# Image-row buffers of their own, 32 + 5 row stores and a new order of the last gates in a fused embedding, attention and expert kernel

### What is the reference?

```python
# 8 batches, 37 image rows (class row + 36 patches) and 128 text rows each, width 256
h = concat([tok(x), txt(x_txt, mask)], axis=1)          # (8, 165, 256)
h = h + attention(layernorm(h))                          # 16 heads, causal, rotary
z = layernorm(h)
idx = argmax(z @ Wg + bg, axis=-1)                       # one of 4 experts a row
y = einsum('bld,edf->belf', z, W1) + b1                  # d=256, f=1024
y = einsum('belf,efd->beld', gelu(y), W2) + b2
out = h + y[expert idx of the row]
```

### What was edited?

Each image tile gets a buffer of its own, and VectorE no longer waits for a store before it writes one. Each 37-row store becomes one of 32 and one of 5 rows. VectorE's gate of image tile 1 comes after `turned(7)` instead of before it. One weight half moves from batch 6 to batch 7 on ScalarE and GpSimd. The two position tables are loaded with 128 rows instead of 111.

```diff
+EVEN = 32
-        rows = [sb(f"rows{i}", [P, 2 * D], f32) for i in range(3)]
+        rows = [sb(f"rows{i}", [P, 2 * D], f32) for i in range(2 + IT)]
         w_halves = [(n, k) for n in range(2 * NE) for k in range(2)]
+        w_of = [w_halves[2 * t + 1:2 * t + 3] for t in range(B - 2)] + [w_halves[-3:-2], w_halves[-2:]]
-            sp.dma_start(base1[0:IPB * IMG, :], base_pos).then_inc(ld_pos, 16)
-            sp.dma_start(base2[0:IPB * IMG, :], base_add).then_inc(ld_pos, 16)
+            sp.dma_start(base1[:, :], base_pos).then_inc(ld_pos, 16)
+            sp.dma_start(base2[:, :], base_add).then_inc(ld_pos, 16)
             def keep_img(i):
                 n, m = img_rows(i)
                 sp.wait_ge(fin[1].sem, fin[1].at(i, "x"))
-                for j in range(n):
-                    sp.dma_start(tokrows[(IPB * i + j) * T:(IPB * i + j) * T + IMG, :],
-                                 rows[2][j * IMG:(j + 1) * IMG, :]).then_inc(store[2], 16)
+                for a, z in ((0, EVEN), (EVEN, IMG)):
+                    for j in range(n):
+                        at = (IPB * i + j) * T
+                        sp.dma_start(tokrows[at + a:at + z, :], rows[2 + i][j * IMG + a:j * IMG + z, :]).then_inc(store[2], 16)
@@ GpSimd, then ScalarE
-                for half in w_halves[2 * t + 1:2 * t + 3]:
+                for half in w_of[t]:
@@ GpSimd, before the gathers
-            pool.wait_ge(store[2], 16 * (Steps.LEAD + B))
+            pool.wait_ge(store[2], 16 * (Steps.LEAD + 2 * B))
@@ VectorE
             def residual_rows(r, u, buf, bk, kept, residual, m=P):
-                dve.wait_ge(store[buf], kept)
+                if kept is not None:
+                    dve.wait_ge(store[buf], kept)
             def image(i):
-                residual_rows(i, 1, 2, bK, 16 * (L + IPB * i), h_img[0:m, i, :], m)
-                statistics(i, 1, 2, m)
+                residual_rows(i, 1, 2 + i, bK, None, h_img[0:m, i, :], m)
+                statistics(i, 1, 2 + i, m)
+            def image_gate(i):
+                gate(i, 1, 2 + i, B + i, img_rows(i)[1])
             gate(6, 0, 0, 6)
-            gate(1, 1, 2, B + 1, img_rows(1)[1])
             turned(7)
+            image_gate(1)
             text(7)
             image(2)
             gate(7, 0, 1, 7)
-            gate(2, 1, 2, B + 2, img_rows(2)[1])
+            image_gate(2)
```

More of the change, by code:

```diff
@@ L900, in batch @@
                 if t == 7:
-                    gate(0, 1, 2, B, img_rows(0)[1])
+                    image_gate(0)
                 if t >= 1:
@@ L1522 @@
         "tok_tab": a["L0_txt_token_W"], "patches": blocks(pt), "w_patch": blocks(a["L0_tok_W"].T),
-        "base_pos": np.tile(pos, (IPB, 1)), "base_add": np.tile(add, (IPB, 1)), "pos_txt": a["L0_txt_pos_W"],
+        "base_pos": np.tile(pos, (IPB + 1, 1))[:P], "base_add": np.tile(add, (IPB + 1, 1))[:P], "pos_txt": a["L0_txt_pos_W"],
         "ids": a["x_txt"].T, "types": a["mask_BS_i1_0"].T, "w_small": w_small, "cols": cols,
```

### What did one profiled run look like?

The page is one execution under the profiler, slowest core; times in us unless marked ns, Lnnn a source line. Parts: engine busy times, 40 slices in busy tenths (PEclk is TensorE's granted clock), DMA queues, the critical chain, the costliest instruction groups (busy, mean ns, idle before and its releaser), DMA issues.

```text
span 329.8 us, 10254 instructions
## 1 busy us (share of the span) xinstructions
PE 230.0 (70%) x3897; PEld 181.0 (55%) x3897; DVE 201.2 (61%) x492; ACT 139.0 (42%) x294; POOL 107.6 (33%) x118
## 2 busy tenths in 40 slices
PE   0830076678989898999798503011899999999992
PEld 0520065356767676676566402000788888888882
DVE  1739865583858778786848547284356555655641
ACT  1009225618585858677648502000233424333340
POOL 5815927020523325160606121102222242233112
PEclk9995557999999999999979955755699999999999
DMA  5797000000303041313320101012212112112000
GB/s 165 220 338 313 0 0 2 0 5 2 129 4 130 5 161 21 144 27 138 84 111 5 49 13 42 17 49 66 66 35 64 50 47 90 50 50 75 33 9 1
DMA packets 7357, 23.16 MB, mean 70 GB/s; under 512 B 1602, under 2 KB 2082, under 8 KB 6036
## 3 DMA queue, kind: packets, MB, share of 16 engines
q1 hardware_dynamic: 5140, 16.48, 14.6%
q0 software_dynamic: 2176, 6.07, 6.0%
HBM read 18.49 MB, written 4.54 MB: 70 GB/s over the span
## 4 chain that ended last, share of the span: by engine, by line
PE 52%; DVE 24%; DMA 11%; issue 5%; ACT 3%; POOL 3%; POOLq 0%; SPq 0%; DVEq 0%; ACTq 0%
DMA tokrows<-rows 6%; PE banks L1366 6%; DVE mx_b L802 5%; PE banks L1380 5%; PE banks L1119 4%; PE banks L1136 4%; PE banks L1368 4%; PE banks L1367 4%; PE banks L1382 4%; PE banks L1381 4%; PE banks L1192 3%; DVE x L830 3%; DMA h_txt<-tok_tab,ids_sb 3%; PE banks L1255 3%; POOL h_txt L395 2%
## 5 line engine op out<-in xcount | busy, mean ns | idle before, releaser
L663 ACT ACTIVATE junk<-banks,col 128x128 f32<-128x128 f32 x112 | 32.0, 369 | 88.6 <-PE banks L1368 88.6
L1366 PE MATMUL banks<-probs,wh 128*128 128x128 f16 x224 | 47.1, 225 | 1.3 <-DVE probs L1015 1.2
L1368 PE MATMUL banks<-probs,wl 128*128 128x128 f16 x224 | 46.8, 223 | 0.0
L1367 PE MATMUL banks<-probs,wh 128*128 128x128 f16 x224 | 46.8, 224 | 0.0
L476 POOL TENSOR_TENSOR wl<-shared,wh 128x1024 f16<-128x1024 f32 x16 | 33.9, 2136 | 33.5 <-ACT wh L623 33.5
L506 POOL DMA_INDIRECT shared<-tokrows,from_rows x14 | 13.9, 993 | 62.8 <-DVE shared L1022 50.9
L1380 PE MATMUL banks<-wh,probs 128*128 x112 | 30.7, 274 | 0.7 <-DVE probs L1031 0.3
L1382 PE MATMUL banks<-wl,probs 128*128 x112 | 30.5, 272 | 0.0
L1381 PE MATMUL banks<-wh,probs 128*128 x112 | 30.5, 272 | 0.0
L802 DVE TENSOR_REDUCE mx_b<-banks 128x8 f32<-128x512 f32 (+2 forms) x24 | 26.7, 1140 | 4.6 <-PE banks L1146 4.6
L1366 PEld LDWEIGHTS banks<-probs,wh 128*128 x224 | 22.2, 99 | 8.1 <-issue 3.6
(11 more groups left out here) (171 smaller groups left out, 602.8 us busy)
## 6 DMA issues: line engine op xcount, KB each, us to landing
shared<-w_exp SPq DMA_DIRECT2D x8, 1024.0 KB, 5.3
tokrows<-rows SPq DMA_DIRECT2D x8, 256.0 KB, 3.7
rb<-rows_b SPq DMA_DIRECT2D x1, 1026.0 KB, 12.5
shared<-w_small SPq DMA_DIRECT2D x1, 1024.0 KB, 9.7
shared<-patches SPq DMA_DIRECT2D x3, 296.0 KB, 4.1
shared<-w_patch SPq DMA_DIRECT2D x3, 256.0 KB, 4.7
tokrows<-rows SPq DMA_DIRECT2D x8, 74.0 KB
rb<-rows_b SPq DMA_DIRECT2D x1, 384.0 KB, 7.7
```

Of the source, the lines that this page charges most:

```text
L663: act.activation(gf[:, n, :], hidden[par][n // 4][:, (n % 4) * P:(n % 4 + 1) * P], ACT.Gelu, bias=col[:, bass.ds(e * KF + (6 + n), 1)], sc ...
L1366: mm(o, wh[k][:, bass.ds(at, P)], xs[par][:, 0, k, :], start=k == 0, stop=False)
L1367: mm(o, wh[k][:, bass.ds(at, P)], xs[par][:, 1, k, :], start=False, stop=False)
L1368: last = mm(o, wl[k][:, bass.ds(at, P)], xs[par][:, 0, k, :], start=False, stop=k == K2 - 1)
```

### How fast was the old version?

| What | Value |
|---|---|
| median of 3 runs | 333.6 us |
| profiled execution, its own time / span | 331.71 / 329.8 us |
| busy share PE, DVE, ACT, POOL | 70%, 61%, 42%, 33% |
| TensorE granted clock, mean over the span | 0.885 |
| PE busy, granted clock, 183.60 to 194.20 us | 2.77 us, 0.77 |
| PE busy, granted clock, 194.20 to 229.40 us (four stretches) | 0.00, 2.74, 0.00, 1.53 us; 0.50 to 0.66 |
| PE busy, granted clock, 229.40 to 329.80 us (experts) | 91.80 us, 0.96 |
| text store, 256 KB, issue to landing (median of 8) | 3.7 us |
| image store, 37 rows of 2 KB, 8 of them | 74 KB each |

### What happened to the run time?

Faster: a run takes 5.3% less time than it did.

The kernel takes 314.87 us after the change (median of 4, 312.85 to 318.5) and 333.33 us before it (median of 4, 331.89 to 334.01): a ratio of 0.9468, 95% interval 0.9411 to 0.9526. The span of the profiled execution went from 329.8 to 312.2 us. In the eight traces of this document the part ahead of that stretch takes 169.40 to 177.31 us and the part behind it 103.9 to 104.2 us: what varies by itself lies ahead.

The account below looks back on a forecast made before the run. VectorE was taken to bound the kernel from about 184 us to the first gather; 8.24 + 5.96 + 1.56 + 0.39 = 16.15 us would go, moving the gather from 225.59 to about 209 us. Forecast 317.0 us, between 313.5 and 320.0 us.

Parts of the forecast that it names:

- Both store waits disappear, 14.20 us.: VectorE before the rows of image tiles 1 and 2: separate buffers remove its waits of 8.24 and 5.96 us for stores.
- A store that still took 10.4 us would delay the gather and cost 3 us.: Last image rows, ready at about 200 us: with four issues they would land at about 212 us, costing 3 us of gain.
- The feared queue of image stores up to 227 us: 16 image stores, not held apart by VectorE's waits, queue until about 227 us; kernel takes about 335 us; slower 0.02.
- The new gate order hides the 1.56 us wait for TensorE's output product.: Tile 1's 2 us gate, behind the last transposed output, fills VectorE's 1.56 us wait for TensorE; most of that goes.
- The moved weight half saves 0.39 us in batch 6 and fits into batch 7 for nothing.: Two ScalarE passes leave batch 6, saving most of 0.39 us before VectorE's 178.53 us instruction; they fit in batch 7.
- The sum, 16.15 us.: 8.24 + 5.96 + 1.56 + 0.39 us; the end of the sort and the gather at 225.59 us move to about 209 us.
- The 128-row tables may take some tenths at the start.: Crowded loads at the kernel's start: the 128-row position tables may take some tenths from them.

### Why was the prediction right?

The prediction was 317.0 us, range 313.5 to 320.0 us; measured 314.87 us. The main cause of the gain is that VectorE no longer stands still for the stores of the image rows in the change-over from attention to the experts. Before, the three 37-row stores of a tile, 222 KB together, ran at about 20 to 27 GB/s and landed 10.4 us after the last was issued, and VectorE had to wait for them before it could write the one shared image buffer: 8.24 and 5.96 us, on the chain that sets the end. With neither the separate buffers nor the split stores, but all the rest of the change, the stretch from batch 6's first reciprocal to the first gather took 52.29 us; with both it takes 35.57 us (51.75 us before the change).

The stretch from batch 6's first reciprocal to the first gather shrank by 16.18 us. Read off by the distance of the same VectorE instructions in the two traces:

| Where | us gained |
|---|---|
| wait before the rows of image tile 1 | 8.33 |
| wait before the rows of image tile 2 | 6.05 |
| gate of tile 1 put into VectorE's wait for TensorE | 1.62 |
| turned output of batch 6 starts sooner (weight half moved) | 0.49 |
| turned output of batch 6 no longer held up by GpSimd | 1.40 |
| first expert logit after batch 7's normalisation held up by GpSimd | -1.80 |
| small differences | 0.09 |

- *Both store waits disappear, 14.20 us.* Right: 14.38 us. What the prediction put down to the buffers alone can be had in two ways, though. With the buffers but whole 37-row stores the stretch is 37.76 us, 2.19 us over the changed kernel; with one buffer but split stores it is 36.81 us, 1.24 us over it; with neither it is 16.72 us over it. Either part alone recovers most of these 16.72 us, so their gains must not be added.
- *A store that still took 10.4 us would delay the gather and cost 3 us.* The mechanism was right; with whole stores in separate buffers the gather waited for the last image store and lost 2.19 us. Split, a tile's stores landed 1.35 us after the last issue (with one buffer, where VectorE's wait shows it), and in the changed kernel the gather goes by the sort. The feared queue of image stores up to 227 us didn't come: even as whole 37-row stores in separate buffers the last landed at 208.60 us.
- *The new gate order hides the 1.56 us wait for TensorE's output product.* Right: with the old order put back the wait is there with the same 1.56 us, and the stretch is 1.66 us longer.
- *The moved weight half saves 0.39 us in batch 6 and fits into batch 7 for nothing.* The total of the sum survived this step, but the step is wrong on both counts, though ScalarE's passes did fit. It saved 1.89 us in batch 6, because VectorE's turned output (two inputs in SBUF) had also been held up there by GpSimd's subtraction, and it cost 1.80 us in batch 7, where GpSimd's second subtraction now holds up VectorE's expert logit (also two inputs in SBUF): 2.23 us instead of 0.42. With the half put back the stretch is 35.65 us, so the move nets 0.08 us. The prediction looked only at when GpSimd would be done, not at whom it would hold up meanwhile. The Trainium skill, "SBUF — State Buffer", section "SBUF: two separate sides", says that a VectorE instruction with two SBUF inputs and a GpSimd one that reads SBUF exclude each other for a whole instruction; the stall, which moved with GpSimd's work, agrees.
- *The sum, 16.15 us.* The stretch gained 16.18 us. That it came out so exactly is luck: two terms that the prediction had missed, +1.50 and -1.80 us in the moved half, nearly cancel. Taken from the 333.6 us before, the sum gives 317.45 us; the prediction says 317.0 us.
- *The 128-row tables may take some tenths at the start.* Not shown: with the 111-row tables put back VectorE got the gathered rows at 18.94 us, against 19.2 to 21.7 us in six runs with 128 rows, so the larger tables are not seen to gain anything.

The measured gain is 18.46 us of the median, 2.3 us more than the sum. In the profiled executions 1.30 us lie ahead of the stretch, and they go with TensorE's clock: at 163 us the changed kernel was 0.26 us behind, and from there to the stretch the same 204 recorded products took 9.97 us of busy time before, at a granted clock of 0.84, and 8.41 us after, at 1.00: 1.56 us less, the 1.30 and the 0.26 us. The lines from 163 us to the stretch, before and then after (after the colon the length, busy times of TensorE's products, of its weight loads, of VectorE, ScalarE and GpSimd, granted clock, DMA share, GB/s):

```profile
163.00:173.84 10.84, 9.97 (x204) 7.19 (x208) 4.36 (x18) 4.78 (x10) 1.10 (x4) 0.84 0.35 135
163.00:172.54 9.54, 8.41 (x204) 6.48 (x208) 4.63 (x19) 4.79 (x10) 1.37 (x4) 1.00 0.43 160
```

No part of the change acts there; why the clock was lower in that one execution stays open. With times of the changed kernel spread over 312.85 to 318.5 us, a rest of this size is not settled by any run here. Nor are the 16.18 us shown for every execution: in a later comparison the shortest time of the kernel before, 323.32 us, and that of the changed kernel with the weight half put back, 313.41 us, are only 9.9 us apart, and no trace of the former was kept.

### What carries over to other kernels?

Look for a store that lands late for its size: three stores with 222 KB together in 10 us beside one of 256 KB in under 4 us looked here like stores that aren't spread over the DMA engines, and cutting off the odd rows repaired it for all that waited on them. Separate buffers and a faster store cure the same wait, so price them together. When work is moved to another engine's free time, check which instructions of a neighbour run at that moment, not only whether the engine itself has room: here a GpSimd subtraction beside VectorE's reciprocals cost nothing, and one beside a VectorE instruction with two SBUF inputs cost up to 1.80 us.

### What did the runs show of the hardware?

A 32-row and a 5-row store instead of one of 37 rows cost twice the issues (a tile's six took 2.32 us on SyncE, its three 1.08 us). The stores still landed 1.35 us instead of 10.4 us after the last issue, and from the first issue to the end of VectorE's wait it took 3.5 us (184.55 to 188.04 us) instead of 11.2 us (176.64 to 187.84 us) with one buffer in both. A GpSimd subtraction of 2.1 us stretched a VectorE instruction with two SBUF operands to 2.23 us from 0.42. VectorE's reciprocal from PSUM beside the subtraction ahead of it (185.35 us) took 1.18 us, and those with none beside them took 1.16 and 1.19 us (183.91 and 172.54 us).
